# Loading the scan output one step ahead in a fused Mamba and attention kernel, with its last stage one step later

### What is the reference?

```python
xr, gate = jnp.split(x @ W_in.T, 2, axis=-1)            # 512 + 512
xc = silu(conv4(xr + t_emb) + b_conv); xn = layernorm(xc) * ln_g + ln_b
Bm, Cm, dt = jnp.split(xn @ W_xproj.T, 3, axis=-1)
Ad = 1.0 + dt' * A;  Bd = Bm * min(norm(xn), 1)         # 16 states
def step(h, inputs):                                    # 64 tokens in order
    h = clip(h * ad + bd * xt, -10, 10)
    return h, einsum('bd,bdh->bh', ct, h)               # "scan output" ys
y = ys + D * xn
x = x + (y * silu(gate)) @ W_out.T
x = x + attention(x * s1, ...)                          # 16 heads, softmax
```

### What was edited?

`C_LAG` becomes 17, so every part of stage C runs one step later against A and B, and the loop has one step more (`STEP_COUNT` = TILES + C_LAG + 4). On SP, `load_y(c0)` becomes `load_y(c0 + 1)` and moves behind `load_dx(c0 + 1)`, and so behind the storing and loading of a new chain's coefficients too. Tile n's load stays in step n + 16; its readers move to step n + 17.

```diff
-    C_LAG = 16
+    C_LAG = 17
...
                 load_cx(c0 + 1)
-                load_y(c0)
                 if chain_due(i, 1) is not None:
                     store_b(chain_due(i, 1))
                     load_w(chain_due(i, 1))
                 load_dx(c0 + 1)
+                load_y(c0 + 1)
                 load_wu(c0 - 2)
```

### Where does the old version spend its time?

The page is one execution under the profiler, slowest core; times in us unless marked ns, Lnnn a source line. Parts: engine busy times, 40 slices in busy tenths (PEclk is TensorE's granted clock), DMA queues, the critical chain, the costliest instruction groups (busy, mean ns, idle before and its releaser), DMA issues. The chain is left out here.

```text
span 2102.0 us, 41471 instructions
## 1 busy us (share of the span) xinstructions
PE 1717.2 (82%) x12460; PEld 1094.0 (52%) x12460; DVE 1346.7 (64%) x2306; ACT 1164.4 (55%) x2921; POOL 1224.8 (58%) x1874
## 2 busy tenths in 40 slices
PE   4339777988898888889888889888889878989775
PEld 4333333555555555556555555555556545555554
DVE  1315766767777777677776767677777767775321
ACT  5455544656666666566665666655666643344432
POOL 0786756766666676666676666666666753322220
PEclk8556889989999999999998999999999999999976
DMA  3023564545555445555454555445555445432110
GB/s 91 29 68 86 121 130 112 122 108 124 122 122 125 110 123 117 124 118 132 114 125 112 124 124 121 112 119 115 123 121 126 113 115 130 113 88 72 60 39 18
DMA packets 222715, 224.27 MB, mean 107 GB/s; under 512 B 54240, under 2 KB 179552, under 8 KB 222496
## 3 DMA queue, kind: packets, MB, share of 16 engines
q1 hardware_dynamic: 222496, 221.62, 44.2%
HBM read 150.36 MB, written 71.17 MB: 105 GB/s over the span
## 5 line engine op out<-in xcount | busy, mean ns | idle before, releaser
L1478 DVE CUSTOM_DVE_ANT_0 gc<-ps_u,gc,hi 128x512 f32<-128x512 f32 x1008 | 779.3, 805 | 87.8 <-PE ps_u L874 68.9
L890 PE MATMUL ps_y<-gc,cms 128*32 128x512 f32 x2048 | 304.5, 625 | 6.6 <-POOL cms L656 6.5
L1160 ACT ACTIVATE a_tap<-a_xr,conv_w 128x128 f32<-128x128 f32 x768 | 246.1, 401 | 17.0 <-DVE a_xr L1410 15.4
L677 POOL TENSOR_TENSOR c_yd<-c_dx,c_y 128x512 f32<-128x512 f32 x64 | 81.1, 1268 | 293.1 <-issue 293.1
L1538 DVE TENSOR_REDUCE c_mx<-ps 128x8 f32<-128x512 f32 x128 | 82.5, 686 | 221.1 <-PE ps L995 221.1
L874 PE MATMUL ps_u<-xs_sb,stage 64*128 64x512 bf16 x1024 | 195.1, 430 | 20.9 <-issue 13.3
L928 PE MATMUL ps<-ident,c_yg 128*128 128x128 f32 x256 | 56.6, 360 | 178.1 <-POOL c_yg L685 178.1
L1246 ACT ACTIVATE c_ygT<-ps 128x512 f32<-128x512 f32 x64 | 38.3, 598 | 294.1 <-PE ps L928 294.1
L534 POOL TENSOR_TENSOR a_tap<-a_tap 128x512 f32<-128x512 f32 x128 | 163.3, 1276 | 34.6 <-ACT a_tap L1160 34.6
L937 PE MATMUL ps<-WoutT,c_ygT 128*128 128x256 f32 x512 | 161.0, 468 | 1.6 <-ACT c_ygT L1246 1.6
L928 PEld LDWEIGHTS ps<-ident,c_yg 128*128 128x128 f32 x256 | 36.3, 178 | 232.2 <-POOL c_yg L685 227.2
(11 more groups left out here) (168 smaller groups left out, 3755.1 us busy)
## 6 DMA issues: line engine op xcount, KB each, us to landing
xs_sb<-xn_parts SPq DMA_DIRECT2D x256, 192.0 KB
xn_parts<-a_parts SPq DMA_DIRECT2D x128, 192.0 KB, 3.0
skip_d_xn<-a_dx SPq DMA_DIRECT2D x64, 256.0 KB, 2.0
xs_sb<-xn_parts SPq DMA_DIRECT2D x128, 128.0 KB
scan_out<-y_sb SPq DMA_DIRECT2D x256, 64.0 KB
c_dx<-skip_d_xn SPq DMA_DIRECT2D x64, 256.0 KB, 2.8
c_y<-scan_out SPq DMA_DIRECT2D x64, 256.0 KB, 5.3
c_wu<-style_rows SPq DMA_DIRECT2D x128, 128.0 KB, 3.1
```

What stands on the lines that cost most here:

```text
L890: pe.matmul(ps_y[quad:quad + 32, :], cms[:, slice_no(*chain_of(sig, r)) % 2, v, r, 32 * u:32 * (u + 1)], gc[r][:, (2 * u + v) % RING, :], ...
L1160: ins = act.activation(a_tap[:, tap, m, :].rearrange("p (r t) -> p r t", r=2), a_xr[:, m, :, tap:tap + S], ACT.Identity, bias=bias, scale= ...
L1478: dve._custom_dve(bass.dve_ops.TENSOR_ADD_SAT, out=gc[r][:, t % RING, :], in0=ps_u[r][t % 2][:, :], in1=before, s0=hi[:, c % 4, col:col + ...
```

### What were the times without the change?

| | us |
|---|---|
| median of 3 runs | 2093.51 (2093.47 to 2097.35) |
| profiled execution, whole | 2103.94 |
| profiled execution, span (first to last instruction) | 2102.0 |
| mean granted TensorE clock in it | 0.888 of full speed |

### What happened to the run time?

New time over old: 0.8842, so faster.

| | before | changed |
|---|---|---|
| median of the runs, us | 2093.53 (2093.47 to 2097.35, 4 runs) | 1851.87 (1850.73 to 1853.52, 4 runs) |
| profiled execution, whole, us | 2103.94 | 1853.52 |
| its span, us | 2102.0 | 1851.6 |
| mean granted TensorE clock | 0.888 | 0.928 |

The ratio is 0.8842 with a 95% interval of 0.8827 to 0.8858: faster by 11.6%. The forecast was 1870.0 in a range of 1850 to 1925, so the range held it and the forecast was 18 us (1%) too slow.

What follows compares the result with a forecast made beforehand. No engine is full; TensorE waits at L928 behind the late load of c_y, which also lowers its clock. 2102.0 - 178.1 - 63 + 15.7 = 1876.6 us span, 1878.5 with surroundings, less 0.5% gives 1870; range 1850 to 1925.

Steps and rivals of the forecast that it cites:

- The bound and the wait: GpSimd's c_yd waits for the late-issued load of c_y, delaying TensorE's L928; all 178.1 us there go.
- The clock: TensorE's clock falls with the pause ahead of L928; without it full clock returns, 63 us over 50 tiles.
- The step at full clock: Middle steps of A+B+C without the wait: three in four take 23.73 us, the fourth 24.39, mean 23.90.
- From the span to the median: Last term: the profiled execution lay 0.5% above the median, so 1878.5 us was lowered to 1870.
- The step more: Stage C starting one step later adds a loop step: 17.5 + 22.1 - 23.9 = +15.7 us.
- Four C-only steps of 22: At the program's end, a sign of being right: three C-only steps of 22 us become four.
- The margins: Slack before TensorE waits: 0.9 us for c_yg at L928, 1.1 us for the chain's weight loads.
- The clock that stays low: Rival, 10%: some other pause takes over as trigger and TensorE's clock stays low, giving 1932 us.
- late weights: Rival, 8%: the chain's weights reach TensorE late, missed by 2 us in 13 steps, 26 us, giving 1896.
- another link: Rival, 6%: something else is 1 us late in every step, 35 to 50 us, giving 1905 to 1920.
- VectorE holds GpSimd up: Rival, 2%: VectorE slows GpSimd's moved c_yd and c_yg by 0.8 us each, about 35 us, giving 1905.
- the wait was not c_y's: Rival, 3%: c_dx decides c_yd's wait, so nothing is gained and the added step costs +11, giving 2104.

Runs made afterwards that it cites:

- e1: The kernel before with C_LAG 17 alone, the load of c_y left in its reader's step: 2101.46 us, ratio 1.0028.
- e7: The changed kernel with 8 memsets ahead of c_yd on GpSimd, delaying c_yg by 4.20 us: 2125.05 us, ratio 1.0149.
- e6: The changed kernel with 4 memsets ahead of c_yd on GpSimd, delaying c_yg by 2.10 us: 1942.84 us, ratio 0.9272.
- e10: The changed kernel with 6 memsets ahead of c_yd on GpSimd, delaying c_yg by 3.15 us: 2047.13 us, ratio 0.9779.
- e9: The changed kernel with 2 memsets (1.05 us) behind c_yg on GpSimd, where they cannot delay it: 1884.19 us, ratio 0.901.
- e2: The changed kernel with C_LAG 18 in place of 17, one step more again: 1869.59 us, ratio 0.8934.
- e5: The changed kernel with 2 memsets ahead of c_yd on GpSimd, delaying c_yg by 1.05 us: 1886.85 us, ratio 0.9005.
- e4: The changed kernel with GpSimd's cms products (spread_c) ahead of a new chain's preparation (split_b): 1846.8 us, ratio 0.8823.
- e8: The changed kernel with the load of c_y, still one step ahead, put before the chain's store and weight loads on SP: 1853.89 us, ratio 0.8857.

### Why was the prediction right, and where it was off?

**The bound and the wait: right.** The argument from the earlier trace rows, that a sum of two loaded buffers waits for the load issued last, held. The 293.1 us before c_yd are 0.0, the 178.1 us before L928 are 0.2. e1 shows that it was the load, and e7, where 4.2 us of delay ahead of c_yg alone bring the time back to 1.5% above the kernel before, that this path carried the gain.

**The clock: right.** It is 1.00 over the 43 steps where it was 0.93. The delays turn this from a guess about neighbours into a cause: pauses of up to 1.7 us (e6) left it at 1.00, pauses of 2.0 to 2.8 (e10) brought it to 0.95, and with 3.61 on average (e7) it fell below that of before. The amount of work does not explain it: TensorE's busy share in e10 (987.59 of 1092.90, 90%) is close to that of the B+C steps (91%), which stay at 1.00. By the Trainium skill (TensorE: Matmul & The Clock Gate, section Why this matters for your kernels) an idle gap between bursts of matmuls, if long enough, brings the clock down to its lower level. The runs agree that a gap does it; the length that the page gives for such gaps is above the pauses of e10, and there the measurement decides.

**The step at full clock: the sum's mis-sized term.** The prediction took "three steps in four take 23.73 and the fourth 24.39, mean 23.90", 1028 us for 43. They took 23.21, 23.89 and 1005.8: 0.5 us less per step and 21.9 us less in all, of the 25.0 by which the span (1851.6) fell short of the sum's 1876.6. The 23.73 came from a step behind a pause, and such a step is not free of it, though the clock is full. Here is that step before, ScalarE and TensorE:

```profile
1086.20 0.66 PE L928 MATMUL ps<-ident,c_yg 128*128 128x128 f32 x4 [3.18 <-POOL c_yg L685]
...
1094.60 0.64 ACT L1170 ACTIVATE a_th<-a_cv 128x512 f32<-128x512 f32 x1 [1.31 <-POOL a_cv L542]
1095.26 1.09 ACT L1311 ACTIVATE c_pT<-ps 128x512 f32<-128x512 f32 x2
...
1096.49 0.41 PE L946 MATMUL ps<-ident,c_z 128*128 128x128 f32 x2 [0.22 <-ACT c_pT L1311]
...
1099.20 1.13 PE L1017 MATMUL ps<-c_vbd,c_pT 128*64 128x34 f32 x32
```

and with the change:

```profile
1035.82 0.66 PE L928 MATMUL ps<-ident,c_yg 128*128 128x128 f32 x4
...
1042.90 0.63 ACT L1170 ACTIVATE a_th<-a_cv 128x512 f32<-128x512 f32 x1
1044.32 1.09 ACT L1311 ACTIVATE c_pT<-ps 128x512 f32<-128x512 f32 x2 [0.78 <-PE ps L1005]
...
1045.82 0.44 PE L946 MATMUL ps<-ident,c_z 128*128 128x128 f32 x2
...
1048.37 1.13 PE L1017 MATMUL ps<-c_vbd,c_pT 128*64 128x34 f32 x32
```

Counted from L928, a_th came 8.40 us later before and comes 7.08 now. Before, GpSimd's late c_yd pushed everything behind it on GpSimd; so c_pT stood 9.06 behind L928 (8.50 now), L946 10.29 (10.00), L1017 13.00 (12.55). That is 0.45 of the 0.52; the remaining 0.07 is that the prediction ended the step with the modelled end of a row rather than with the next start. It is the same path on which e9 lost its time. The warning was in the prediction's own row: 0.23 us of the 23.73 were idle, named at L946. The prediction read the 23.50 us of busy time as "it is full", but the same work is 23.21 us in the changed kernel at the same clock: a busy sum can hold short waits. The bound "0.3 us less per step, 1855" was in the right direction.

**From the span to the median: wrong, and it hid a part of the error.** The prediction took 8.5 us off because the profiled execution of before lay 0.5% above the median. With the change it lies 0.1% above (1853.52 to 1851.87). So the terms were 21.9 (steps) and 3.1 (the rest of the program; the A+B step that was added, step 16, took 16.65 us, not 17.5) too high, and this one 6.9 too low: 18.1 in all.

**The step more: right**, 16.4 to 17.7 by e2 against 15.7. **The B+C steps: right**, unchanged. **Four C-only steps of 22: right in the mean.** From L928 of tile 59 to that of tile 63 they took 19.21, 23.24, 24.05 and 22.24 us, 88.7 in all or 22.2 each. The step ahead of them, in which the scan ends, took 19.36 (19.79 before).

**The margins: right at L928, too narrow a view of the rest.** c_yg had 0.75 us (0.9 predicted). The weight loads are the other one: the step below ends its loads at 1036.71 + 4.73 = 1041.44, with 1.4 of landing 1042.84, and the block that reads them starts at 1044.21.

```profile
1036.71 4.73 SPq L387 DMA_DIRECT2D stage<-b_parts  x8
...
1044.21 0.68 PE L874 MATMUL ps_u<-xs_sb,stage 64*128 64x512 bf16 x4
```

A margin of 1.4 (1.1 predicted), missed once, by 0.3 us. But GpSimd's own slack is 0.4, not 0.9: e5 and e9.

**The rivals.** The clock that stays low did not come, nor late weights beyond 0.3 us, nor another link; runs show what a part of each costs (e10, e4's 0.7 us, e9). That VectorE holds GpSimd up did not show: c_yd took 1275 ns on average and 1268 before. By the Trainium skill (SBUF — State Buffer, section Who interferes with whom) a VectorE instruction with two inputs in SBUF holds off a GpSimd instruction that reads SBUF. In the step at 1077.58 the VectorE instructions beside c_yd each have an input in PSUM (c_f from ps, gc from ps_u), and no run here moved one with two inputs in SBUF onto it. That the wait was not c_y's is refuted by the first profile.

**Open:** of the 0.64 us that a delay of GpSimd costs per step beside L928, 0.28 are a named wait for c_pT. The starts place the rest at L1005 (0.15) and between L946 and L1017 (0.18), of which a part is named for c_zT; what holds L1005 is named only once in 40 steps (ScalarE's c_vbd, 0.2 us). No run removed c_pT's dependence, so that all of it goes by ScalarE is argued and not shown.

### What carries over to other kernels?

Where an engine waits in every step for a load that is issued in that same step, give the load a step of its own, even at the price of a step more; the run with the lag alone and the run with one lag more price the two parts. Take the cost of a wait-free step from a step that does not follow a pause either, since the engine that was late pushes its other consumers. And do not read an engine's slack at one reader: delay it by a microsecond, once ahead of that reader and once behind it.

### What had not been expected of the hardware

The clock falls behind shorter pauses than the waits of the kernel before would suggest. With otherwise equal work, 40 pauses with a longest of 1.7 us cost only their own length (clock 1.00), and 40 pauses with a longest of 2.8 and a mean of 2.47 took another 1.09 us each (0.95); in the step shown, even the transposes right behind 2.60 us of pause ran at the low level. But the length alone does not decide: five pauses of 2.0 us in e10 were followed by a fall and five were not, and in the kernel before the step behind a pause of 3.18 us (1086.20) stayed at 1.00. What else decides is open.

The transfer of c_y landed in 3.2 us (median) where it had taken 5.3, with the same 256 KB. Its place behind c_dx is not the reason: in e8 it stands ahead of c_dx, where it stood before, and lands in 3.0. In both it is issued only once c_yd of the tile before is done, 2.0 us behind the load of c_x in the step of e8 shown above, while the kernel before issued it at once; that this later time is the reason was not tested. Nothing depends on it, as it has a whole step.
